# Sixteen first loads moved from a casting queue to float32 loads with a cast on the vector engine

**Profile.** How to read it: one execution, slowest core, us unless ns; L and a number is a source line. 1 busy time by engine, 2 the same in 40 slices (tenths; PEclk the granted TensorE clock), 3 DMA queues, 4 the chain that set the end, 5 groups by cost and what they waited for, 6 DMA issues and landing times.

```text
span 1880.8 us, 31480 instructions; the slowest of 8 cores (1877.9 to 1880.8 us)
## 1 busy us (share of the span) xinstructions
PE 1836.1 (98%) x11208; PEld 929.4 (49%) x11208; DVE 622.7 (33%) x1406; ACT 690.2 (37%) x1027; POOL 137.3 (7%) x269
## 2 busy tenths in 40 slices
PE   6999999999999999999999999999999999999996
PEld 2444455555555555555544444444555444444453
DVE  0497633333333333333310011111863022221067
ACT  2453566666666666666610011111671000000034
POOL 2110100000000000000010000000011001010000
PEclk9999999999999999999999999999999999999998
DMA  9996183333333343333395544453797555555426
GB/s 149 167 149 99 19 128 57 58 59 57 60 64 60 62 65 59 58 57 57 45 159 79 79 75 75 76 79 78 204 178 110 82 82 75 84 75 77 62 113 246
DMA packets 82501, 169.98 MB, mean 90 GB/s; under 512 B 41136, under 2 KB 43824, under 8 KB 82352
## 3 DMA queue, kind: packets, MB, share of 16 engines
q0 software_dynamic: 37008, 125.91, 43.5%
q1 hardware_dynamic: 9504, 33.66, 5.4%
q10 hardware_dynamic: 35840, 8.40, 2.5%
HBM read 268.66 MB, written 16.78 MB: 152 GB/s over the span
## 4 chain that ended last, share of the span: by engine, by line
PE 93%; DMA 3%; ACTq 1%; issue 1%; ACT 1%; DVE 0%; DVEq 0%; POOLq 0%
PE ps L532 46%; PE ps L395 23%; PE ps L480 7%; PE ps L457 6%; PE ps L349 5%; DMA RING<-wkv 2%; DMA XO<-xt 1%; ACTq L758 1%; PE ps L594 1%; PE ps L551 1%; PE ps L432 1%; PE ps L610 1%; PE ps L424 1%; PE ps L622 1%; PE ps L407 1%
## 5 line engine op out<-in xcount | busy, mean ns | idle before, releaser
L395 PE MATMUL ps<-XO,RING 128*128 128x512 bf16 x2048 | 540.4, 379 | 0.0
L785 ACT ACTIVATE PRB<-ps,ST 128x512 bf16<-128x512 f32 (+2 forms) x640 | 408.2, 643 | 249.0 <-PE ps L457 234.7
L532 PE MATMUL ps<-RING,X3T 128*128 128x512 bf16 x2048 | 457.0, 379 | 0.0
L532 PE MATMUL ps<-RING,AT 128*128 128x512 bf16 x1992 | 433.9, 379 | 0.3 <-issue 0.3
L532 PEld LDWEIGHTS ps<-RING,X3T 128*128 128x128 bf16 x2048 | 198.9, 98 | 233.4
L532 PEld LDWEIGHTS ps<-RING,AT 128*128 128x128 bf16 x1992 | 193.9, 98 | 229.9 <-issue 0.5
L395 PEld LDWEIGHTS ps<-XO,RING 128*128 128x128 bf16 x2048 | 193.2, 98 | 155.9 <-issue 7.6
L480 PEld LDWEIGHTS ps<-KV,PRB 128*128 128x128 bf16 x2304 | 183.2, 98 | 150.2 <-issue 1.7
L480 PE MATMUL ps<-KV,PRB 128*128 128x129 bf16 x2304 | 236.2, 221 | 0.8 <-DVE ON L1058 0.5
L457 PE MATMUL ps<-QT,KV 128*128 128x512 bf16 (+3 forms) x768 | 229.2, 326 | 4.9 <-ACT PRB L785 4.1
L812 ACT ACTIVATE AU<-ps 128x512 bf16<-128x512 f32 x64 | 38.2, 597 | 352.9 <-PE ps L532 352.9
(11 more groups left out here) (144 smaller groups left out, 1088.4 us busy)
## 6 DMA issues: line engine op xcount, KB each, us to landing
RING<-wq POOLq DMA_DIRECT2D x64, 512.0 KB, 6.2
RING<-wo POOLq DMA_DIRECT2D x64, 512.0 KB, 5.9
RING<-wb POOLq DMA_DIRECT2D x64, 512.0 KB, 6.0
out<-OUT SPq DMA_DIRECT2D x17, 512.0 KB, 3.7
XT<-xt POOLq DMA_DIRECT2D x16, 512.0 KB, 24.9
STG<-xq SPq DMA_DIRECT2D x16, 512.0 KB, 6.3
XQR<-xq SPq DMA_DIRECT2D x16, 512.0 KB, 5.4
XO<-xt POOLq DMA_DIRECT2D x15, 512.0 KB, 25.8
```

What stands on the lines that cost most here:

```text
L395: ins = e.matmul(out=self.bk(banks[half]), lhsT=self.RING[:, col:col + 128], rhs=self.XO[:, 16384 * half + 512 * ic:16384 * half + 512 * ( ...
L532: ins = e.matmul(out=self.bk(b), lhsT=A[:, a:a + 128], rhs=self.RING[:, off + 512 * c:off + 512 * (c + 1)], start=(start and c == 0), stop ...
L785: e.activation(out=self.PRB[:, pb:pb + tot], in_=self.bk(J % 2, 0, tot), func=AF.Exp, bias=self.st(24 + h % 3), scale=ISQ).then_inc(self.s ...
```

**Starting point.**

| | before |
|---|---|
| median of 3 runs | 1882.82 us (1882.69 to 1882.88) |
| profiled execution, its own time | 1882.37 us |
| its span, slowest core | 1880.8 us |
| TensorE busy | 1836.1 us (98%) |
| VectorE / ScalarE / GpSimd busy | 622.7 / 690.2 / 137.3 us |
| casting queue (q0): data written | 125.91 MB |
| sync queue (q1): data | 33.66 MB |

**Task.**

```python
def attn(x):                                    # x: normalised, (4, 2048, 4096)
    q  = x @ Wq.T                               # 32 heads of 128
    kc = x @ Wk_down.T                          # 8 x 32 latents per token
    vc = x @ Wv_down.T                          # 8 x 32
    lat = concat([kc, vc])                      # 512 latents per token
    k, v = halves(lat); k = k @ Wk_up.T; v = v @ Wv_up.T
    return causal_softmax(q @ k.T * scale) @ v @ Wo.T

x = x + layernorm(attn(layernorm(x)))
x = x + layernorm(ffn(layernorm(x)))            # ffn: x @ W_base.T + b + top-2 of 8 LoRA experts
```

**Modification.** The sixteen first units, weights and first token group in turn, are loaded as float32 from the sync engine's queue into a new buffer RAW of eight units, which lies where the later token groups' tile XT will be. VectorE copies each unit from RAW into its place as bfloat16, ahead of its other work in this stage. TensorE and ScalarE wait for the casts instead of the loads. GpSimd's casting queue keeps the other 24 units; the first eight of them (the second token group) wait for casts 9 to 15 and the last cast, the others for the unit eight places before. The ring's semaphores count one load less in slots 0 to 7.

```diff
     def gpsimd(self, e):
-        for n in range(40):
-            if n >= 8:
-                what, m = x_item(n - 8)
-                if what == "x" and m == 7:
-                    e.wait_ge(self.l_piece[3], 16)
-                else:
-                    e.wait_ge(self.l_slot[m] if what == "w" else self.l_x[m], 16)
-            what, m = x_item(n)
-            if what == "w":
-                e.dma_start(out=self.RING[:, 2048 * m:2048 * (m + 1)], in_=self.wkv_h[m]).then_inc(self.l_slot[m], 16)
-                continue
...
+        for m in range(8, 32):
+            if m < 16:
+                e.wait_ge(self.s_cast, m + 1 if m < 15 else 19)
+            else:
+                e.wait_ge(self.l_x[m - 8], 16)
             t, off = self.x_place(m // 8, m % 8)
...
+            e.dma_start(out=t[:, off:off + 2048], in_=self.xt_h[m]).then_inc(self.l_x[m], 16)

+    def load_first(self, e, j):
+
+        src = (self.xt_h if j % 2 else self.wkv_h)[j // 2]
+        raw = 2048 * (j % 8)
+        if j >= 8:
+            e.wait_ge(self.s_cast, j - 7)
+        if j < 15:
+            e.dma_start(out=self.RAW[:, raw:raw + 2048], in_=src).then_inc(self.l_raw[j % 8], 16)
+            return
+        for i in range(4):
+            e.dma_start(out=self.RAW[:, raw + 512 * i:raw + 512 * (i + 1)],
+                        in_=src[:, 512 * i:512 * (i + 1)]).then_inc(self.l_piece[i], 16)
+
     def sync(self, e):
+        for j in range(16):
+            self.load_first(e, j)
         e.wait_ge(self.s_sqsum, 24)

     def pe_latents(self, e):
...
                 if s == 0:
-                    e.wait_ge(self.l_slot[q], 16)
-                if (s, q) != (0, 7):
+                    e.wait_ge(self.s_cast, 2 * q + 1 + (q < 7))
+                else:
                     e.wait_ge(self.l_x[8 * s + q], 16)
...
                     if (s, q) == (0, 7) and fc == 0:
-                        e.wait_ge(self.l_piece[i], 16)
+                        e.wait_ge(self.s_cast, 16 + i)

+    def dve_cast(self, e):
+        for j in range(16):
+            raw = 2048 * (j % 8)
+            t, off = self.x_place(0, j // 2) if j % 2 else (self.RING, 2048 * (j // 2))
+            if j < 15:
+                e.wait_ge(self.l_raw[j % 8], 16 * (j // 8 + 1))
+                e.tensor_copy(out=t[:, off:off + 2048], in_=self.RAW[:, raw:raw + 2048]).then_inc(self.s_cast, 1)
+                continue
+            for i in range(4):
+                e.wait_ge(self.l_piece[i], 16)
+                e.tensor_copy(out=t[:, off + 512 * i:off + 512 * (i + 1)],
+                              in_=self.RAW[:, raw + 512 * i:raw + 512 * (i + 1)]).then_inc(self.s_cast, 1)
+
     def dve_latents(self, e):
+        self.dve_cast(e)
```

More of the change, by code:

```diff
@@ L57 @@
 BACK = (0, 1, 3)
-def x_item(n):
-    return ("w" if n % 2 == 0 else "x", n // 2) if n < 16 else ("x", n - 8)
 def unit_value(n):
-    return 16 * (n // NSLOT + (2 if n % NSLOT < 8 else 1))
+    return 16 * (n // NSLOT + 1)
 class Program:
@@ L97, in __init__ @@
         self.XT = at("XT", 32768, BF16, K)
+        self.RAW = at("RAW", 16384, F32, K)
         self.WKU = at("WKU", 4096, BF16, K)
@@ L136, in __init__ @@
         self.l_x = [sem(f"l_x{i}") for i in range(32)]
+        self.l_raw = [sem(f"l_raw{i}") for i in range(8)]
         self.l_piece = [sem(f"l_piece{i}") for i in range(4)]
@@ L147, in __init__ @@
         self.s_square, self.s_raw, self.s_strip, self.s_std = sem("s_square"), sem("s_raw"), sem("s_strip"), sem("s_std")
+        self.s_cast = sem("s_cast")
         self.s_const, self.s_negcs, self.s_stat, self.s_tmp = sem("s_const"), sem("s_negcs"), sem("s_stat"), sem("s_tmp")
@@ L221, in gpsimd @@
     def gpsimd(self, e):
-        for n in range(40):
-            if n >= 8:
-                what, m = x_item(n - 8)
-                if what == "x" and m == 7:
-                    e.wait_ge(self.l_piece[3], 16)
-                else:
-                    e.wait_ge(self.l_slot[m] if what == "w" else self.l_x[m], 16)
-            what, m = x_item(n)
-            if what == "w":
-                e.dma_start(out=self.RING[:, 2048 * m:2048 * (m + 1)], in_=self.wkv_h[m]).then_inc(self.l_slot[m], 16)
-                continue
-            t, off = self.x_place(m // 8, m % 8)
[L234 to L239, removed]
+        for m in range(8, 32):
[3 more added lines that the diff above has]
+                e.wait_ge(self.l_x[m - 8], 16)
+            t, off = self.x_place(m // 8, m % 8)
+            e.dma_start(out=t[:, off:off + 2048], in_=self.xt_h[m]).then_inc(self.l_x[m], 16)
         e.wait_ge(self.s_sqsum, 24)
@@ L711, in act_latents @@
                 n = 8 * s + q
-                if n == 7:
-                    for i in range(4):
-                        e.wait_ge(self.l_piece[i], 16)
+                if s == 0:
+                    e.wait_ge(self.s_cast, 2 * n + 2 if n < 7 else 19)
                 else:
```

**Predicted.** The prediction took the kernel as bound by its loads where the change acts: 19 us more for shared queues, less 2 us net from the start and 1 to 2 us at TensorE, +15 us, giving 1897.5 us, range 1884 to 1903.

**Effect.** Run time went up by 1.2%.

The change made the kernel slower: 1908.05 us (median) against 1882.76 us, ratio 1.0125 with a 95% interval of 1.011 to 1.0139. The profiled execution took 1907.6 us, with a span of 1906.0 us on its slowest core; it was 1882.37 us and 1880.8 us before.

What follows compares the result with a forecast made beforehand.

Steps and rivals of the forecast that it cites:

- the first group's loads set the end: Loads of latents' weights and first token group, 8.02 to 61.65 us: a delay there delays the kernel's end about one for one.
- float32 without a cast costs the engines the same: First sixteen units: loading float32 uncast hardly changes DMA cost, 3.2 us per unit against 3.4 us on the casting queue.
- the start gains 2 us net: First sixteen units: float32 and earlier issue give 2 to 4 us, casts behind landings take about 2 us back; 2 us net.
- the two queues share alike, so that 5.7 units take another 3.3 us each, 19 us: Last six or seven first-group units, from about 33 us: beside GpSimd's queue each takes twice 3.3 us, 19 us more.
- TensorE wins 1 to 2 us because the second group is already there: Start of the second token group: its loads are there when TensorE asks for them, saving 1 to 2 us.
- a bound, seven units of 3.3 us: At most seven second-group units are released ahead of the last cast: loss at most 23 us less the start's gain.
- the prediction's strongest way to the other side (1880 us): Engines serve the sync queue first, the sixteen units keep their pace, the earlier start shows: 1880 us; faster had chance 0.08.
- the float32 path itself been slow: Rival from the experiments, no chance given: doubled float32 bytes and chained casts are slow; with held loads 1900 us or above.
- any overlap of the queues cost the whole: Rival from the experiments, no chance given: queues disturb each other whatever the amount; three units ahead give 1903 us or above.

**Why the prediction was too low.**

The main cause of the loss: the second token group's loads now stand in a queue of their own, the engines serve both queues in turn, and seven units of the second group (loads of 1 MB) went ahead of the last piece of the first group's sixteen. That piece landed at 81.43 us instead of 58.38 us, and TensorE started the second group at 85.7 instead of 61.9 us, nearly all of the span's 25.2 us. With the second group's loads held until the last cast the changed kernel took 1.0029 of the time before instead of 1.0125, and with three units let ahead 1.0055.

The prediction had the mechanism, and put the time at 1897.5 us, with 1903 us as the upper end. The time of 1908 us lay above it. Its sum was 19 us for the shared engines, less 2 us from the start and 1 to 2 us at TensorE; measured were 23.0 us at the last landing, 0.7 us more from there to the second group's start and 1.4 us behind it, 25.2 us in the span. Point by point:

- **That the first group's loads set the end: right.** From the second group's first multiplications to the end of the span it was 1818.9 us before and 1820.3 us after.
- **That float32 without a cast costs the engines the same: right.** With the sync queue alone the units came every 3.24 us on average, against 3.32 us before. With the second group's loads held in both kernels, the one with float32 loads and casts and the one with casting loads had the same ratio, 1.0029, to the kernel before. The float32 path is neither the loss nor a gain beyond the interval of about 2 us.
- **That the start gains 2 us net: nothing of it came.** The second unit landed at 12.01 us, 11.84 us before. By the tenth unit the changed kernel was 0.4 us ahead (38.61 us, where TensorE before the change started this unit, as it landed, at 39.05 us); a cast of 1.23 us behind each landing takes more than that.
- **That the two queues share alike, so that 5.7 units take another 3.3 us each, 19 us: this step failed, by its size.** It gave every unit, the last too, half of the engines' time, and the engines shared by packets: 538 and 532 from 42 to 66 us, 182 and 180 from 66.5 to 72.5 us. While both queues carried rows that read 8 KB, equal packets meant about equal shares of the time: of the first group's units, counted from 0, number 10 was not yet slowed (2.85 us) and numbers 11 to 14 took 6.2 us each, near the 6.6 us of the estimate, for GpSimd's first load was issued at 37.05 us and not at about 33 us. Units 10 to 14 together lost 27.7 - 5 x 3.3 = 11 us, less than the 16.5 us that the estimate has for five. The last unit was cut into four transfers with rows of 2 KB, as before the change, where one queue kept the order. Now the other queue moved a packet that read 8 KB for about every one of these short ones: 15.2 us instead of 3.3 us, another 12 us. The sum is 23 us, not 19 us. Loaded as one transfer, the unit took 6.5 us, six units overtook instead of seven, and the kernel was 6 us faster than with four (ratio 1.0093). The four pieces were not slow by themselves: with the second group's loads held they all landed within 2.57 us of the unit before.
- **That TensorE wins 1 to 2 us because the second group is already there: wrong in sign.** From the last landing to the second group's start it took 3.5 us before and 4.2 us after. TensorE did not have to wait for the second group's first load any more, as it had done for 0.94 us before the change. But it was busy for only 3.73 of the 10 us from 70 to 80 us, and its granted clock was 0.63 of full speed on average there and 0.69 from 80 to 90 us, against 1.00 from 60 to 70 us before. Four multiplications behind a piece took 1.87 us there, where sixteen take 3.61 us at the full clock.

The prediction itself named a bound, seven units of 3.3 us, 23 us less the gain at the start. The landings reached 81.4 - 58.4 = 23.0 us and the time went past it. All seven units did overtake, each at 3.7 us, counted from the 55.25 us at which the last piece landed with none ahead, and the gain at the start and the one at TensorE did not come.

The rivals fell by number. Had the engines served the sync queue first, as the prediction's strongest way to the other side (1880 us) had it, the first group's units would have kept their 3.24 us; four of them took 6.2 us each and the last 15.2 us. Had the float32 path itself been slow, the kernel with held loads would have stayed above 1900 us; it took 1886.16 us. Had any overlap of the queues cost the whole, three units let ahead would have cost as much as seven; they cost 10.3 us (1881.1 x 0.0055), and the last piece landed at 66.18 us.

The Trainium skill, DMA: Bandwidth & Descriptors, section "Queues, rings and completion order", states that an engine goes round the queues that have work and takes a packet from each; the packet counts of this trace, 538 and 532, agree. The Trainium skill, on the same page, section "Rules for kernel authors", says that spreading loads over several issuing engines brings no bandwidth, since all share the same 16 engines. The trace agrees on that too, with 16 engines busy at 101.0% with one queue and 52.6% + 47.1% with two.

What stays open: how much of the 5.5 us that the hold costs is the wait for the first held load and how much the slower clock behind it. In the changed kernel with the hold, the slowest core started the second group 0.5 us later than before the change, its first sixteen multiplications took 2.9 us longer, and its span was 4.0 us longer. Two cores started at 60.9 and 61.3 us, kept the full clock (3.61 us) and ended at 1878.0 and 1878.3 us; the other six started at 62.4 to 64.0 us, needed 5.1 to 6.5 us and ended at 1882.2 to 1884.8 us. Late start and low clock come together there, and no run parts them. Letting one or two units ahead was not tried.

**What to carry to other kernels.**

One queue is an order of priority; when a stretch waits for its loads, moving some of them to a second queue gives that order up, and each later load that overtakes the last needed piece costs about its whole transfer (2.9 to 3.7 us for 1 MB read here, against 3.24 us alone). Hold later loads back until the urgent ones have landed (the hold cost 5.5 us here), or keep both in one queue, as the kernel before does, which was the fastest of all. Where two queues did overlap here, the one with the shorter rows lost: cutting the last, most urgent unit into 2 KB rows more than doubled its time.

**What was not expected of the hardware.**

- Two queues with work moved nearly equal numbers of packets at both sizes tried, 538 and 532, then 182 and 180; a packet was a row, so a transfer of 1 MB took 6.5 us with rows of 8 KB and 15.2 us with rows of 2 KB beside the same casting queue.
- Float32 moved unchanged (328 GB/s written, 12 to 36 us in the kernel after) took as long for each unit as float32 cast on its way (163 GB/s written, 20 to 30 us in the kernel before): 3.24 and 3.32 us. For equal bytes read, the halved bytes written brought nothing.
- VectorE's copy of 128 x 2048 float32 to bfloat16 took 1.23 us, less than the 1.91 us that ScalarE needs to square a bfloat16 tile of that size.
